# One weight piece per head: ScalarE, VectorE and GpSimd order in the attention stage of an eight-core kernel

## The chip, the cores and the metric

The kernel runs on the 8 cores of one Trainium2 chip. Each core works on its own share and nothing is exchanged. The metric is the device time of one execution in microseconds (us), which is that of the slowest core.

## What is computed

Four blocks in a row on x (4 x 512 x 512), each added to x with a tanh gate: a top-k graph block, a feed-forward block with a Hadamard rotation, an attention of 16 heads, and a second feed-forward block. The change touches the third and the weights of the fourth:

```
# third block, per head h of 16: an attention with rotated latent queries
q_hk   = (hidden_q @ Wq.T).reshape(B, S, H, K)
q_big  = apply_rope(einsum('bshk,hkq->bshq', q_hk, w_kc_q))
kv_r   = apply_rope(kv_c)
q_r    = einsum('bshq,hqr->bhsr', q_big, W_qr);  k_r = einsum('bld,hdr->bhlr', kv_r, W_kr)
attn   = softmax(einsum('bhsr,bhlr->bhsl', q_r, k_r))
ctx    = einsum('bhsd,hkd->bhsk', einsum('bhsl,bld->bhsd', attn, kv_r), w_kc_kv)
out    = ctx @ Wo.T
# fourth block: every weight is made ternary, from a mean of magnitudes
scale  = 1.0 / maximum(mean(abs(w)), EPS)
w_q    = clip(round(w * scale), -1, 1) / scale
```

## The kernel before

A core owns 256 of the 512 rows of one batch element. The program is written out by hand for each engine and ordered by semaphores; nothing is scheduled by a planner. The stages are front (first block), feed0 (second), attend (third) and feed1 (fourth).

**Slots.** The attention is a software pipeline over `SLOTS = range(-3, 17)`. In slot s TensorE runs, in this order: `second` of head s+2 (L1066), `turn` of head s, first half (transposes, L1097), `first` of head s+3 (L1052 to L1056), `turn` of s, second half, `third` of s+1 (L1074), `key` of s+2 (L1081), `context` of s (L1105 to L1109), `score` of s+1 (L1090, L1091), `latent` of s (L1115) and `output` of s-1 (L1123 to L1128). The other engines do what lies between:

- VectorE rotates head s+2 (`rotate_first`, `rotate_second` and `rotate_third`, L1281 to L1294, from PSUM into r1 and r2), with the low parts el of the turned probabilities in between (`low`, L1273). It makes woh, the high part of the output weights (`output_high`, a copy of 128x512, L1304), the low parts of qs and kl (L1333, L1308), the maxima (L1257), latl (L1343), and it scales the probabilities e (`scaled`, L1268).
- ScalarE copies eh (`high`, L1193), qk, qs, kh, wqh (L1200), cx and lat (L1240) out of PSUM and takes the exponentials e (`power`, L1180).
- GpSimd makes wql (`query_low`, L1355) and wol (`output_low`, L1360), the low parts of the weights, and adds the two rotated parts (`turned`, L1365). `third` of a head waits for its sum, and `output` for wol.

`key` of head s+2 takes the bank that the rotation reads, so it waits until the sixth product of head s+2 (L1294) is done.

**Weight pieces.** The weights of feed1 are 12 pieces of 1 MB (`PIECES`), made ternary while the attention runs. For each piece ScalarE sums the magnitudes (`magnitude`, L322), the means of pieces 0 to 7 and of 8 to 11 go over TensorE and VectorE (`mean_tensor`, `mean_vector`, in the slots of `MEANS1`), GpSimd scales and rounds (`round_piece`, L362), and ScalarE takes the sign (`sign_piece`, L369). In which slot each is done stands in the tables `MAGS1`, `ROUNDS1` and `SIGNS1`. Where a slot has two pieces of a kind, ScalarE does the first one between its two copies eh (L1217) and the last one at the slot's end (L1246):

```
        part = slice(-1, None) if last else slice(0, -1)
        for i in MAGS1.get(s, ())[part]:
            magnitude(e, w, K, 1, i)
        for i in SIGNS1.get(s, ())[part]:
            sign_piece(e, w, K, 1, i)
```

GpSimd does its roundings last in the slot, after a wait until the probabilities of the next head are scaled (L1379).

Of the kernel before, what the change touches and what calls it, by code (L numbers as in the profile page):

```python
# [25 lines left out]
NT = OWN // 128  # L26
# [3 lines left out]
NH = 16  # L30
PIECES = 12
# [882 lines left out]
def feed0_scalar(e, w, K):  # L914
    S_ = K.S
    w.wait_ge(S_["kvlow"], 1)
    e.activation(K.told[:, 3:4], K.magic[:], ACT.Silu).then_inc(S_["table"], 1)
    for t in range(NT):
        w.wait_ge(S_["xtr"], t + 1)
        e.activation(K.xth[:, t, :], feed0_bank(K, t)[:], ACT.Copy).then_inc(S_["xth"], 1)  # L920
    codes(e, w, K, 0, 0)
    for x in range(NX + 2):
        if x < NX:
            silu(e, w, K, 0, x)
        if x == 0:
            codes(e, w, K, 0, 1)
        y = x - 1
        if 0 <= y < NX:
            w.wait_ge(S_["utr"], y + 1)
            w.wait_ge(S_["uhad"], y - 1)  # L930
            e.activation(K.ut[:, y % 2, :], K.PS[6][:], ACT.Copy).then_inc(S_["ut"], 1)
        y = x - 2
        if 0 <= y < NX:
            w.wait_ge(S_["uhad"], y + 1)
            w.wait_ge(S_["utr"], y + 1)
            e.activation(K.u[:, y // 4, 512 * (y % 4):512 * (y % 4) + 512], K.PS[7][:], ACT.Copy).then_inc(S_["uev"], 1)
    for h in range(2):
        shift_scalar(e, w, K, 0, 0, h)
        whole_scalar(e, w, K, 0, 0, h)
    for h in range(2):  # L940
        columns(e, w, K, 0, 0, h)
    shift_scalar(e, w, K, 0, 1, 1)
    for h in range(2):
        columns(e, w, K, 0, 1, h)

# [81 lines left out]
def heads(h):  # L1027
    return 0 <= h < NH
# [132 lines left out]

MEANS1 = (3, 5)
MAGS1 = {-3: (0,), -2: (1,), -1: (2, 3), 0: (4, 5), 1: (6,), 2: (7, 8), 3: (9, 10), 4: (11,)}
ROUNDS1 = {4: (0,), 5: (1, 2), 6: (3,), 7: (4, 5), 8: (6, 7), 9: (8,), 10: (9,), 11: (10, 11)}
LATE = (-1, 0)
SIGNS1 = {s + 1: pieces for s, pieces in ROUNDS1.items()}


def attend_scalar(e, w, K):
    S_, PS = K.S, K.PS
# [6 lines left out]
        c = slice(x % 4, x % 4 + 1)  # L1179
        e.activation(K.e[:, t, :], PS[6 + t][:], ACT.Exp, bias=K.nm[:, c], accum_out=K.sm[:, c]).then_inc(S_["exp"], 1)  # L1180

    def weights(s, last):

        part = slice(-1, None) if last else slice(0, -1)
        for i in MAGS1.get(s, ())[part]:
            magnitude(e, w, K, 1, i)
        for i in SIGNS1.get(s, ())[part]:
            sign_piece(e, w, K, 1, i)

    def high(h, t):  # L1190
        w.wait_ge(S_["turn"], NT * h + t + 1)
# [17 lines left out]
    for t in range(NT):  # L1209
        w.wait_ge(S_["antr"], t + 1)  # L1210
        e.activation(K.hT[:, :, 128 * t:128 * t + 128], PS[6 + t][:].rearrange("p (k n) -> p k n", k=4), ACT.Copy).then_inc(S_["hT"], 1)
        if t == 0:
            key_high(0)
    for s in SLOTS:
        if heads(s):
            high(s, 0)
        weights(s, 0)  # L1217
        h = s + 3
        if heads(h):
            w.wait_ge(S_["first"], h + 1)  # L1220
# [4 lines left out]
        h = s + 1  # L1225
# [17 lines left out]
                power(s + 1, t)  # L1243
        if heads(s + 4) and s in LATE:
            query_high(s + 4)
        weights(s, 1)  # L1246


def attend_vector(e, w, dc, K):
# [65 lines left out]
        e.tensor_tensor(K.hTl[:, :, c], PS[6 + t][:].rearrange("p (k n) -> p k n", k=4), K.hT[:, :, c].bitcast(F32), ALU.subtract).then_inc(S_["hTl"], 1)  # L1315
    w.wait_ge(S_["d_tabs"], 16)
    for s in SLOTS:
        if heads(s + 2):
            rotate_first(s + 2)
            rotate_second(s + 2)  # L1320
# [3 lines left out]
            rotate_third(s + 2)  # L1324
        if heads(s):
            low(s, 1)
        for h in (s - 1, s):
            if heads(h) and (h == s - 1 < NH - 1 or h == s == NH - 1):
                output_high(h)
        h = s + 1  # L1330
        if heads(h):
            w.wait_ge(S_["qh"], h + 1)
# [17 lines left out]
def attend_gpsimd(e, w, K):  # L1350
    S_ = K.S
# [14 lines left out]

    query_low(0)
    for s in SLOTS:
        for h in (s - 1, s):
            if heads(h) and (h == s - 1 < NH - 1 or h == s == NH - 1):  # L1370
                output_low(h)
        if heads(s + 4) and s >= 0:
            query_low(s + 4)
        if heads(s + 2):
            turned(s + 2)
        if heads(s + 4) and s < 0:
            query_low(s + 4)
        for i in ROUNDS1.get(s, ()):
            w.wait_ge(S_["prob"], NT * (s + 2))  # L1379
            round_piece(e, w, K, 1, i)  # L1380

# [265 lines left out]
```

## Time and profile before

| what | value |
|---|---|
| median of 3 runs | 373.32 us (373.18 to 402.83) |
| the profiled execution, its own time | 373.42 us |
| span of its slowest core (core 6) | 371.6 us |
| spans of the eight cores | 368.7 to 371.6 us |
| busy in the span: TensorE, VectorE, ScalarE, GpSimd | 74%, 80%, 67%, 37% |
| the chain that ended last, by engine | TensorE 46%, VectorE 24%, ScalarE 12%, issue 11%, GpSimd 3% |

The span goes from the first to the last instruction of a core; the execution's own time is 1.8 us more. In the profile PE is TensorE, PEld its weight loads, DVE VectorE, ACT ScalarE, POOL GpSimd and SPq the queue that issues the transfers; L and a number is a line of the kernel before. Idle time in square brackets is what an engine stood still ahead of the row, with what released it. A row's duration can overlap the start of the next one on the same engine by some hundredths of a microsecond.

### The profile page before, as it was taken

To read this page: it belongs to the slowest core of one execution; us is meant where nothing else is said; L and a number is where in the kernel's file an instruction comes from. 1 tells how busy PE (TensorE), PEld (TensorE's weight loads), DVE (VectorE), ACT (ScalarE), POOL (GpSimd) and SP (SyncE) were. 2 spreads that over 40 slices of the span, in tenths; PEclk is the share of its full clock that TensorE was granted. 3 is DMA by queue.
4 is the path that set the end of the run, shared out by engine and by line. 5 is a ranking of instruction groups with operands and counts; after the bars stand their busy time and mean duration, and the time that the engine had idled before them with its cause. 6 is when DMAs were issued, how large, how long until landed. Compare 5 with 4: busy or idle time off the path is not lost.

```text
span 371.6 us, 4901 instructions; the slowest of 8 cores (368.7 to 371.6 us)
## 1 busy us (share of the span) xinstructions
PE 275.8 (74%) x1539; PEld 210.4 (57%) x1546; DVE 295.8 (80%) x858; ACT 247.9 (67%) x396; POOL 136.5 (37%) x117
## 2 busy tenths in 40 slices
PE   7302202018899669688899999999999998898974
PEld 5101101017676436567688888787788876696432
DVE  4899999999769987557778988887798877668761
ACT  2489999996265465467788776767866774422762
POOL 1015991900100001151534466767666833223000
PEclk9855555557999969999999999999999999999989
DMA  7999991000000699995433332233223110000001
GB/s 200 329 325 333 346 328 62 1 1 2 0 0 3 152 319 332 339 318 174 124 113 113 113 116 98 77 110 115 82 90 113 57 58 1 0 2 0 2 0 57
DMA packets 10090, 46.47 MB, mean 125 GB/s; under 512 B 1232, under 2 KB 1488, under 8 KB 6992
## 3 DMA queue, kind: packets, MB, share of 16 engines
q1 hardware_dynamic: 9776, 46.01, 38.7%
q8 instruction: 12, 0.20, 0.2%
q10 hardware_dynamic: 288, 0.14, 0.1%
q14 instruction: 14, 0.11, 0.1%
HBM read 45.63 MB, written 0.52 MB: 124 GB/s over the span
## 4 chain that ended last, share of the span: by engine, by line
PE 46%; DVE 24%; ACT 12%; issue 11%; POOL 3%; DMA 2%; SPq 0%; DVEq 0%; ACTq 0%
DVE marks L510 8%; PE ps L691 5%; PE ps L662 5%; PE ps L1074 4%; PE ps L1081 3%; PE ps L1066 3%; ACT e L1180 3%; PE ps L1097 3%; PE ps L1105 2%; POOL wf L362 2%; PE ps L1109 2%; PE ps L1106 2%; PE ps L1090 2%; PE ps L1115 2%; PE ps L1091 2%
## 5 line engine op out<-in xcount | busy, mean ns | idle before, releaser
L362 POOL TENSOR_SCALAR wf<-wf,winv 128x2048 f32<-128x2048 f32 x24 | 47.2, 1982 | 24.9 <-DVE winv L353 16.6
L510 DVE TENSOR_SCALAR_CACHE_REDUCE marks<-level,mid 128x512 bf16<-128x512 f32 x75 | 55.5, 741 | 0.7
L369 ACT ACTIVATE wb<-wf,nmagic 128x2048 bf16<-128x2048 f32 x24 | 47.8, 1996 | 2.5 <-POOL wf L362 2.5
L322 ACT ACTIVATE junk<-wf 128x2048 bf16<-128x2048 f32 x24 | 45.7, 1903 | 0.1
L339 PE MATMUL ps<-wsum,onesf 128*128 128x1 f32 x24 | 5.6, 355 | 45.8 <-ACT junk L322 45.8
L1360 POOL TENSOR_TENSOR wol<-rb,woh 128x512 fp32r<-128x512 f32 x15 | 19.5, 1300 | 54.3 <-DVE woh L1304 54.3
L377 PE MATMUL ps<-onesf 128*128 128x128 f32 x170 | 23.9, 305 | 19.9 <-DVE cc L572 18.8
L377 PEld LDWEIGHTS ps<-onesf 128*128 128x128 f32 x170 | 23.2, 219 | 20.6 <-DVE cc L572 18.9
L339 PEld LDWEIGHTS ps<-wsum,onesf 128*128 128x128 f32 x24 | 5.3, 328 | 46.8 <-ACT junk L322 46.8
L1273 DVE TENSOR_TENSOR el<-ps,eh 128x512 fp32r<-128x512 f32 x32 | 22.0, 690 | 12.2 <-ACT eh L1193 11.2
L1355 POOL TENSOR_TENSOR wql<-ra,wqh 128x512 fp32r<-128x512 f32 x16 | 20.6, 1287 | 29.6 <-ACT wqh L1200 29.3
L1365 POOL TENSOR_TENSOR r<-r,r 128x768 f32<-128x768 f32 x16 | 29.4, 1838 | 3.8 <-DVE r L1294 3.8
L662 PE MATMUL ps<-wb,xqt 128*128 128x512 bf16 x123 | 28.5, 379 | 2.1 <-ACT xqt L699 2.0
L1257 DVE TENSOR_REDUCE nm<-ps 128x1 f32<-128x512 f32 x32 | 20.6, 686 | 5.8 <-PE ps L1091 5.3
L1066 PE MATMUL ps<-qk,ra 128*128 128x256 f32 x96 | 23.6, 381 | 2.1 <-DVE r L1294 1.4
L1074 PE MATMUL ps<-r,rb 128*128 128x256 f32 x96 | 23.4, 380 | 0.6 <-issue 0.6
L1180 ACT ACTIVATE e<-ps,nm 128x512 f32<-128x512 f32 x32 | 21.6, 686 | 1.4 <-DVE nm L1257 1.4
L1105 PE MATMUL ps<-eh,kvh 128*128 128x256 f32 x64 | 20.4, 353 | 1.5 <-ACT eh L1193 1.3
L817 POOL TENSOR_SCALAR sc<-sc,gs 128x1 f32<-128x1 f32 x4 | 2.4, 600 | 51.9 <-DVE told L759 51.9
L1066 PEld LDWEIGHTS ps<-qk,ra 128*128 128x128 f32 x96 | 17.9, 189 | 5.7 <-ACT qk L1222 2.3
L1097 PE MATMUL ps<-CST,e 128*128 128x128 f32 x128 | 19.5, 276 | 2.0 <-DVE e L1268 2.0
L662 PEld LDWEIGHTS ps<-wb,xqt 128*128 128x128 bf16 x128 | 12.3, 98 | 14.8 <-issue 1.8
(237 smaller groups left out, 802.0 us busy)
## 6 DMA issues: line engine op xcount, KB each, us to landing
wf<-in_wff SPq DMA_DIRECT2D x24, 1024.0 KB, 20.2
ra<-in_wa SPq DMA_DIRECT2D x16, 512.0 KB, 4.2
rb<-in_wb SPq DMA_DIRECT2D x16, 512.0 KB, 4.0
tabs<-in_tabs SPq DMA_DIRECT2D x1, 768.0 KB, 24.9
X<-in_x SPq DMA_DIRECT2D x1, 512.0 KB, 6.8
ktab<-in_kvtabT SPq DMA_DIRECT2D x1, 512.0 KB, 27.7
kvtab<-in_kvtab SPq DMA_DIRECT2D x1, 512.0 KB, 27.3
out<-X SPq DMA_DIRECT2D x2, 256.0 KB, 2.6
```

The source lines that it names most:

```text
L322: e.activation(K.junk[:], K.wf[i][:], ACT.Abs, accum_out=K.wsum[o][:, i:i + 1]).then_inc(S_[f"mag{o}"], 1)
L362: e.tensor_scalar(K.wf[i][:], K.wf[i][:], K.winv[o][:, m:m + 1], MAGIC, ALU.mult, ALU.add).then_inc(S_[f"wround{o}"], 1)
L369: e.activation(K.wb[i][:], K.wf[i][:], ACT.Sign, bias=K.nmagic[:]).then_inc(S_[f"tern{o}"], 1)
L377: e.matmul(K.PS[bank][:, 0:128], K.onesf[:], K.onesf[:], start=True, stop=True)
L510: dc.inc(e.tensor_scalar(K.marks[:, t, :], K.level[:, t, :], K.mid[:, t:t + 1], None, ALU.is_lt, ALU.add, accum_out=K.cnt[:, t:t + 1]))
L662: m = e.matmul(bank[:], K.xqt[:, t, 128 * k:128 * k + 128], K.wb[first + k][:, 512 * n:512 * n + 512], start=k == 0, stop=k == 3)
L1066: m = e.matmul(bank, K.ra[h % RING_A][:, 512 + 128 * c:640 + 128 * c], K.qk[h % 2][:], start=True, stop=True)
L1074: m = e.matmul(PS[5][:, 0:OWN], K.rb[h % RING_B][:, 128 * c:128 * c + 128], K.r1[h % 2][:, c, :], start=c == 0, stop=c == 2)
L1097: m = e.transpose(PS[6 + t][:, 128 * c:128 * c + 128], K.e[:, t, 128 * c:128 * c + 128], K.ident)
L1105: e.matmul(PS[4][:, 0:OWN], K.kvh[:, c, :], K.eh[:, c, :], start=c == 0, stop=False)
L1180: e.activation(K.e[:, t, :], PS[6 + t][:], ACT.Exp, bias=K.nm[:, c], accum_out=K.sm[:, c]).then_inc(S_["exp"], 1)
L1365: e.tensor_tensor(K.r1[h % 2][:], K.r1[h % 2][:], K.r2[h % 2][:], ALU.add).then_inc(S_["radd"], 1)
```

## The change

The tables are replaced by rules that give each slot one piece: the magnitudes of pieces 0, 1 and 2 are done ahead of the slots (piece 0 still in feed0, 1 and 2 beside the copies hT), those of 3 to 11 in slots -3 to 5. Roundings stand in slots 3 to 14, signs of pieces 0 to 8 in slots 6 to 14, and the last three signs behind the last slot. ScalarE does all of this at the end of a slot. VectorE's copy woh of head s-1 moves from behind the second `low` to the head of the slot. GpSimd's order in a slot becomes: rounding, wol, the sum of the rotated parts, wql. The two means move from slots 3 and 5 to slots 2 and 6.

```
@@ feed0_scalar
     shift_scalar(e, w, K, 0, 1, 1)
+    magnitude(e, w, K, 1, 0)
     for h in range(2):
         columns(e, w, K, 0, 1, h)
@@ tables
-MEANS1 = (3, 5)
-MAGS1 = {-3: (0,), -2: (1,), -1: (2, 3), 0: (4, 5), 1: (6,), 2: (7, 8), 3: (9, 10), 4: (11,)}
-ROUNDS1 = {4: (0,), 5: (1, 2), 6: (3,), 7: (4, 5), 8: (6, 7), 9: (8,), 10: (9,), 11: (10, 11)}
+MEANS1 = (2, 6)
+AHEAD = 3
+MAGS1 = {i - 6: i for i in range(AHEAD, PIECES)}
+ROUNDS1 = {i + 3: i for i in range(PIECES)}
 LATE = (-1, 0)
-SIGNS1 = {s + 1: pieces for s, pieces in ROUNDS1.items()}
+SIGNS1 = {i + 6: i for i in range(PIECES - 3)}
@@ attend_scalar
         if t == 0:
             key_high(0)
+        magnitude(e, w, K, 1, 1 + t)
     for s in SLOTS:
         if heads(s):
             high(s, 0)
-        weights(s, 0)
...
-        weights(s, 1)
+        weights(s)
+    for i in range(PIECES - 3, PIECES):
+        sign_piece(e, w, K, 1, i)
@@ attend_vector
     for s in SLOTS:
+        if 0 <= s - 1 < NH - 1:
+            output_high(s - 1)
         if heads(s + 2):
             rotate_first(s + 2)
             rotate_second(s + 2)
...
         if heads(s):
             low(s, 1)
-        for h in (s - 1, s):
-            if heads(h) and (h == s - 1 < NH - 1 or h == s == NH - 1):
-                output_high(h)
+        if s == NH - 1:
+            output_high(s)
@@ attend_gpsimd
     for s in SLOTS:
+        if s - 1 in ROUNDS1:
+            w.wait_ge(S_["prob"], NT * (s + 1))
+            round_piece(e, w, K, 1, ROUNDS1[s - 1])
         for h in (s - 1, s):
             if heads(h) and (h == s - 1 < NH - 1 or h == s == NH - 1):
                 output_low(h)
-        if heads(s + 4) and s >= 0:
-            query_low(s + 4)
         if heads(s + 2):
             turned(s + 2)
-        if heads(s + 4) and s < 0:
+        if heads(s + 4):
             query_low(s + 4)
-        for i in ROUNDS1.get(s, ()):
-            w.wait_ge(S_["prob"], NT * (s + 2))
-            round_piece(e, w, K, 1, i)
```

GpSimd before, from the sum in slot 7 to the sum in slot 8: wf is a piece being rounded, r the rotated parts of a head.

```order
L1365 TENSOR_TENSOR r_139_187<-r_139_187,r_141_189 128x768
L362 TENSOR_SCALAR wf_56_104<-wf_56_104,winv_15_63 128x2048
L362 TENSOR_SCALAR wf_57_105<-wf_57_105,winv_15_63 128x2048
L1360 TENSOR_TENSOR wol_183<-rb_82_130,woh_182 128x512
L1355 TENSOR_TENSOR wql_181<-ra_76_124,wqh_180 128x512
L1365 TENSOR_TENSOR r_138_186<-r_138_186,r_140_188 128x768
```

GpSimd in the changed kernel, from the rounding of piece 4 to that of piece 5 (its line numbers are 4 higher):

```order
L362 TENSOR_SCALAR wf_56_104<-wf_56_104,winv_15_63 128x2048
L1364 TENSOR_TENSOR wol_183<-rb_82_130,woh_182 128x512
L1369 TENSOR_TENSOR r_138_186<-r_138_186,r_140_188 128x768
L1359 TENSOR_TENSOR wql_181<-ra_76_124,wqh_180 128x512
L362 TENSOR_SCALAR wf_57_105<-wf_57_105,winv_15_63 128x2048
```

One rounding stands between two slots in place of two, and the sum now stands ahead of wql.

VectorE before, in one slot of the attention from the last scaling of e to the low part of qs:

```order
L1268 TENSOR_SCALAR e_192<-e_192,ri_202 128x512
L1281 TENSOR_TENSOR r_138_186<-ps,tabs_98 128x512
L1285 TENSOR_TENSOR r_140_188<-ps,tabs_98 128x256
L1286 TENSOR_TENSOR r_140_188<-ps,tabs_98 128x256
L1273 TENSOR_TENSOR el_194<-ps,eh_193 128x4x128
L1292 TENSOR_TENSOR r_138_186<-ps,tabs_98 128x256
L1293 TENSOR_TENSOR r_140_188<-ps,tabs_98 64x256
L1294 TENSOR_TENSOR r_140_188<-ps,tabs_98 64x256
L1273 TENSOR_TENSOR el_194<-ps,eh_193 128x4x128
L1304 CAST woh_182<-rb_82_130 128x512
L1333 TENSOR_TENSOR qs_143_191<-ps,qs_143_191 64x256
```

VectorE in the changed kernel, the same stretch of the same slot up to the first low part:

```order
L1271 TENSOR_SCALAR e_192<-e_192,ri_202 128x512
L1307 CAST woh_182<-rb_82_130 128x512
L1284 TENSOR_TENSOR r_138_186<-ps,tabs_98 128x512
L1288 TENSOR_TENSOR r_140_188<-ps,tabs_98 128x256
L1289 TENSOR_TENSOR r_140_188<-ps,tabs_98 128x256
L1276 TENSOR_TENSOR el_194<-ps,eh_193 128x4x128
```

The copy woh stands between the scaling and the rotations, and no longer behind the second el.

ScalarE before, from the exponentials at the end of slot 14 to the first copy of feed1:

```order
L1180 ACTIVATE e_192,sm_201<-ps,nm_200 128x512 x2
L1193 ACTIVATE eh_193<-ps 128x4x128 x2
L1237 ACTIVATE cx_195<-ps 128x256
L1240 ACTIVATE lat_149_197<-ps 128x256
L1401 ACT_TABLE_LOAD
L1401 ACTIVATE told_57<-magic_58 128x1
L699 ACTIVATE xqt_164<-ps 128x512
```

ScalarE in the changed kernel, the same stretch:

```order
L1182 ACTIVATE e_192,sm_201<-ps,nm_200 128x512 x2
L369 ACTIVATE wb_72_120<-wf_60_108,nmagic_59 128x2048
L1194 ACTIVATE eh_193<-ps 128x4x128 x2
L1238 ACTIVATE cx_195<-ps 128x256
L1241 ACTIVATE lat_149_197<-ps 128x256
L369 ACTIVATE wb_73_121<-wf_61_109,nmagic_59 128x2048
L369 ACTIVATE wb_74_122<-wf_62_110,nmagic_59 128x2048
L369 ACTIVATE wb_75_123<-wf_63_111,nmagic_59 128x2048
L1403 ACT_TABLE_LOAD
L1403 ACTIVATE told_57<-magic_58 128x1
L699 ACTIVATE xqt_164<-ps 128x512
```

A sign (wb) now stands ahead of eh of the last head, as one does ahead of eh of head 14, and three stand between the last lat and the table load of feed1.

## Rows read from the trace of the kernel before

**Rows 1.** Windows between `key` and `key`: length, busy by engine (xcount), PEclk, DMA share, GB/s.

```profile
193.31:203.45 10.14, 10.14 (x60) 8.45 (x59) 8.71 (x18) 8.53 (x18) 4.34 (x3) 1.00 0.30 105
203.45:213.80 10.35, 10.35 (x61) 8.74 (x61) 9.12 (x22) 7.39 (x16) 4.32 (x3) 1.00 0.35 101
...
sum 114.57, PE 112.35 PEld 92.33 DVE 95.03 ACT 84.22 POOL 70.46; mean PE 10.21 PEld 8.39 DVE 8.64 ACT 7.66 POOL 6.41
```

**Rows 2.** Timeline of slot 5: start, duration, engine, line, out<-in [idle before it].

```profile
219.33 1.91 ACT L322 ACTIVATE junk<-wf 128x2048 bf16<-128x2048 f32 x1
219.68 0.49 DVE L1268 TENSOR_SCALAR e<-e,ri 128x512 f32<-128x512 f32 x1
220.26 2.00 POOL L362 TENSOR_SCALAR wf<-wf,winv 128x2048 f32<-128x2048 f32 x1 [1.03 <-DVE e L1268]
220.41 0.69 DVE L1281 TENSOR_TENSOR r<-ps,tabs 128x512 f32<-128x512 f32 x1 [0.24 <-PE ps L1066]
...
221.22 0.60 ACT L1193 ACTIVATE eh<-ps 128x512 fp32r<-128x512 f32 x1
221.34 0.41 DVE L1286 TENSOR_TENSOR r<-ps,tabs 128x256 f32<-128x256 f32 x1
221.85 0.69 DVE L1273 TENSOR_TENSOR el<-ps,eh 128x512 fp32r<-128x512 f32 x1
...
223.35 0.43 DVE L1294 TENSOR_TENSOR r<-ps,tabs 64x256 f32<-64x256 f32 x1
223.93 1.10 PE L1081 MATMUL ps<-kvT,ra 128*128 128x512 f32 x2
```

**Rows 3.** Timeline of slot 6, ahead of which GpSimd rounds two pieces.

```profile
232.65 2.00 ACT L369 ACTIVATE wb<-wf,nmagic 128x2048 bf16<-128x2048 f32 x1 [0.47 <-POOL wf L362]
...
235.44 0.69 DVE L1273 TENSOR_TENSOR el<-ps,eh 128x512 fp32r<-128x512 f32 x1 [1.30 <-ACT eh L1193]
236.04 0.42 DVE L1304 CAST woh<-rb 128x512 fp32r<-128x512 f32 x1
...
239.05 1.83 POOL L1365 TENSOR_TENSOR r<-r,r 128x768 f32<-128x768 f32 x1
239.92 1.24 DVE L1268 TENSOR_SCALAR e<-e,ri 128x512 f32<-128x512 f32 x1
```

**Rows 4.** Timeline of the start of slot 1.

```profile
178.70 1.30 POOL L1355 TENSOR_TENSOR wql<-ra,wqh 128x512 fp32r<-128x512 f32 x1 [9.36 <-ACT wqh L1200]
178.74 0.68 DVE L1281 TENSOR_TENSOR r<-ps,tabs 128x512 f32<-128x512 f32 x1
...
181.04 0.69 DVE L1273 TENSOR_TENSOR el<-ps,eh 128x512 fp32r<-128x512 f32 x1 [0.95 <-ACT eh L1193]
```

**Rows 5.** Timeline of slots 14 and 15, and the first copy of feed1.

```profile
312.75 0.69 ACT L1180 ACTIVATE e<-ps,nm 128x512 f32<-128x512 f32 x1
...
315.91 0.47 PE L1105 MATMUL ps<-eh,kvh 128*128 128x256 f32 x1
...
320.03 0.69 ACT L1180 ACTIVATE e<-ps,nm 128x512 f32<-128x512 f32 x1
...
321.61 1.26 ACT L1193 ACTIVATE eh<-ps 128x512 fp32r<-128x512 f32 x2 [0.80 <-PE ps L1097]
...
338.52 0.60 ACT L699 ACTIVATE xqt<-ps 128x512 bf16<-128x512 bf16 x1 [10.78 <-PE ps L649]
```

**Rows 6.** The first piece's transfer (issue, landing), and ScalarE ahead of the slots.

```profile
L291 SPq DMA_DIRECT2D wf<-in_wff x1: 644/644/644, 125.1 to 125.1; - x1
...
DMA to landing us min/median/max: 11.9/11.9/11.9
...
140.47 1.94 ACT L734 ACTIVATE uqt<-ps 128x1024 bf16<-128x1024 bf16 x2 [3.09 <-PE ps L679]
...
150.03 0.60 ACT L1211 ACTIVATE hT<-ps 128x512 fp32r<-128x512 f32 x1 [2.92 <-PE ps L1043]
...
153.23 0.38 ACT L1222 ACTIVATE qk<-ps 128x256 f32<-128x256 f32 x1 [2.61 <-PE ps L1056]
```

More of the change, by code:

```diff
@@ L1180, in power, with weights @@
         e.activation(K.e[:, t, :], PS[6 + t][:], ACT.Exp, bias=K.nm[:, c], accum_out=K.sm[:, c]).then_inc(S_["exp"], 1)
[L1182 to L1188, printed above, removed]
+    def weights(s):
+        if s in MAGS1:
+            magnitude(e, w, K, 1, MAGS1[s])
+        if s in SIGNS1:
+            sign_piece(e, w, K, 1, SIGNS1[s])
     def high(h, t):
```

## The prediction

> **What bounds the kernel now.** Read the page first: its own time is 373.42 us at a span of 371.6 us, and the median of the runs is 373.32 us, so the two are the same for this purpose. The chain that ended last runs over all engines, so no single busy share decides; the attention has to be read slot by slot. The windows do that [rows 1]. Cut from one `key` matmul to the next, slots 2 to 13 give eleven windows with a sum of 114.57 us. An undisturbed one lasts 10.14 us and TensorE is busy in all of it, at full clock. The two with a mean in them last 10.35 us.
>
> The timeline of an undisturbed slot shows what closes the loop [rows 2]. ScalarE takes its exponentials, then does a weight piece from 219.33 us, and only then the copy eh at 221.22 us. VectorE needs eh for el, which starts at 221.85 us, and behind el stand the last three products of the rotation. The last of them ends at 223.78 us, and `key` starts at 223.93 us. So a slot is a ring: key, context, score, latent, lat, exponentials, weight piece, eh, el, rotation, key. TensorE fills its part of it, and one weight piece is already in the ring. A slot can't get shorter than 10.14 us by taking a second piece away; it can only stop being longer.
>
> The longer slots have two causes in one place [rows 3]. ScalarE's middle sign at 232.65 us had waited 0.47 us for GpSimd's second rounding, and behind it the second eh is late, so that el waits 1.30 us. And GpSimd runs late for the rest of the slot: its sum r (1.83 us from 239.05 us) ends at 240.88 us, and VectorE's scaling of e, which lasts 0.49 us elsewhere [rows 2], takes 1.24 us and ends 0.28 us behind it. The two engines don't overlap there.
>
> The Trainium skill, page "SBUF — State Buffer", section "Who interferes with whom", says that a VectorE copy or tensor_scalar in its two-port modes and a GpSimd instruction shut each other out, for a whole instruction, and that issue order decides which waits. By this rule the trace agrees with the 0.28 us just read. It is the rule that speaks against this change, since woh is such a copy; what it would do is worked out as a rival.
>
> **The steady slots: a gain of 2.6 us.** Eleven windows of 10.14 us would be 111.5 us, so 3.0 us of the 114.57 us are excess [rows 1]. Of these, 2 x 0.21 = 0.4 us belong to the means, which move to other slots and stay. The remaining 2.6 us lie in the slots with two roundings or two signs. The change leaves no slot with two of either, and no weight piece in the middle of a slot. Left over are one magnitude or sign at the end, as in the slots that take 10.14 us now. GpSimd's sum is released by the last rotation at about 223.8 us and now comes ahead of wql, so both are done more than a microsecond ahead of the scaling. I take the whole 2.6 us; the ends are 0 and 3.0.
>
> **The copy woh in its new place: 0.** It lasts 0.42 us [rows 3]. The scaling ends at 220.17 us, so the copy ends by 220.59 us at the latest; the rotation that starts at 220.41 us now, behind 0.24 us of waiting for `second`, would start 0.1 to 0.2 us later. L1286 ends at 221.75 us and el starts at 221.85 us, when eh releases it [rows 2]: 0.10 us are free there, and some hundredths more because each of these rows starts before the last one has ended. The delay and the room are of one size. What comes through is between 0 and 0.1 us in each of 12 slots, so 0 to 1.2 us; I take 0, as eh releases el in the nearest row. Taking 0.42 us out of the middle of the slot gives nothing back: in undisturbed slots nothing waits there. wol, which waits for woh, gets earlier and isn't waited for.
>
> **Slot 1: a cost of 0.3 us.** Here wql of head 4 is released late, by the last wqh of slot 0, and runs from 178.70 to 180.00 us [rows 4]. The rotation starts at 178.74 us today, untouched, since it reads PSUM. The changed kernel has the copy woh of head 0 in just this place. If it fares as the scaling did [rows 3], it ends at 180.28 us, and the rotation starts there. The three rotation instructions take 1.3 us up to el (220.41 to 221.75 us in rows 2), so el starts at 181.6 us in place of 181.04 us. The cost lies between 0 (the copy is first) and 0.55 us; with starts 0.04 us apart I take 0.3.
>
> **Signs in slots 13 and 14: a cost of 1.3 us.** The last sign is in slot 12 now; the changed kernel has one at the end of slots 13 and 14 as well. In those slots TensorE has less to do, and nothing covers them [rows 5]. At the end of slot 13 the second exponential starts at 312.75 us and lets go at 313.4; a sign of 2.0 us brings the first eh to 315.3 and the end of the second, 1.1 us on, to 316.4 us. `context`, which needs both, starts at 315.91 us now: 0.5 us. At the end of slot 14 it is 320.03, 320.7, 322.6 and 323.7 us, against 322.87 us, where eh ends now: 0.8 us. Below, the ends are 0 (neither counts) and, above, 2 x 2.0 = 4.0 us (each sign in full).
>
> **The last three signs and the first three magnitudes: 0.** Three signs are 6.0 us, and ScalarE stands idle for 10.78 us ahead of the first copy of feed1 [rows 5]; if that cover weren't there, each would cost 2.0 us. A magnitude lasts 1.9 us [rows 2]. The first one needs its piece, issued at 125.1 us and landed 11.9 us later, at 137.0 us; the gap in front of the two copies uqt begins at 137.4 us and lasts 3.09 us. The second and third stand in gaps of 2.92 us (ahead of hT) and of 2.61 us (ahead of qk) [rows 6]. A late landing would put its lateness beyond 1.2 us on the path. The transfers' own conditions, `second`, `key` and wql for ra and `out` for rb, aren't moved past anything that is late, and the issuing queue has the same order.
>
> **Sum.** 373.4 - 2.6 + 0 + 0.3 + 1.3 + 0 = 372.4 us, 0.3% less than before. A measurement of this kernel tells a change of about 2% from none; this is well below that.
>
> **Rival 1: the rounding gets in ahead of the copy (slower).** The scaling of e releases GpSimd's rounding and, in the changed kernel, is also followed by woh. Today the rounding starts at 220.26 us, 0.09 us behind the end of the scaling, and lasts 2.0 us [rows 2]. It decides itself at that instant: if the copy isn't under way by 220.26 us, it ends 0.28 us behind the rounding, at 222.5 us, and the rotation starts 2.1 us later than now. About 0.1 us of that is free, and each of the ten slots 4 to 13 would be 2.0 us longer: 372.4 + 20 = 392 us. For it speaks that both want the same instant. Against it: the copy stands next in VectorE's own order and has no wait left, since `output` ended before `second`, on which the rotation waited.
>
> The section of the Trainium skill named above has this rule of issue order; if the copy issues first, the same rule makes the rounding wait 0.4 us, and nobody waits for the rounding.
>
> **Rival 2: woh isn't hidden.** VectorE's own sequence, not eh, sets el. Then 0.1 us, at worst the full 0.42 us, is paid in 12 slots: 373.6 to 377.4 us. For it speaks that the room is 0.10 us by the rows and the delay as much; against it, that the rotation itself waited 0.24 us.
>
> **Rival 3: the tail is free.** The signs of slots 13 and 14 hide and slot 1 costs nothing: 373.4 - 2.6 = 370.8 us. Against it stands the read of `context`, which waits for both eh.
>
> **How the numbers follow.** The forecast, at about 372.4 us, gets 0.70; rival 3 gets 0.08, rival 2 gets 0.14 and rival 1 gets 0.08. The range leaves rival 1 out and the costly part of rival 2. It reaches from 370.8 us, which is rival 3, to 374.4 us, which is the forecast with woh coming through at 0.1 us in 12 slots and the tail 0.8 us dearer. Faster by over 2% is 365.9 us or less, which would need the ring itself to get shorter: 0.01. Slower by over 2% is 380.8 us or more, which is rival 1: 0.08. Within 2%: 0.91.
>
> **What would show it.** Windows from `key` to `key` should be 10.1 to 10.2 us in slots 2 to 13 but for two of 10.35 us, in slots 2 and 6. The scaling of e should be 0.49 us in every slot, and the sum r on GpSimd should end before the next scaling. `context` of slots 14 and 15 should start behind eh, with a sign in front of it. The copy woh should take 0.42 us everywhere but in slot 1. A copy woh of 2 us and more in slots 4 to 15 would be rival 1; el starting right behind L1286 with no wait for eh, in windows of 10.25 us and more, would be rival 2; windows that stay at 10.7 us would mean that two weight pieces in a slot weren't what made them long.

## The result and the profile after

| what | before | after |
|---|---|---|
| median of 22 executions each, same chip | 373.44 us | 371.37 us |
| lowest | 371.86 us | 370.77 us |
| the profiled execution, its own time | 373.42 us | 370.77 us |
| span of its slowest core | 371.6 us (core 6) | 369.0 us (core 3) |

The ratio is 0.9948, with a 95% interval from 0.9937 to 0.9960: 1.9 us less, where the prediction had 1.0 us less. Both are inside 2%, to which it gave 0.91. In some executions the cores of one die are held at a lower clock throughout: these count in the medians of the table, and are left out, as such cores are, of the ratio and of all that follows.

The chain that ended last, by engine, in the page of the changed kernel:

```profile
PE 52%; DVE 25%; ACT 11%; issue 8%; DMA 2%; POOL 1%; SPq 0%; DVEq 0%; ACTq 0%
```

TensorE had 46% and "issue" 11% of it before: more of the chain is now TensorE's own work. The line numbers of the changed kernel are a few higher: `key` L1082, the rotation L1284 to L1297, woh L1307, el L1276, the scaling L1271, GpSimd's sum L1369, wol L1364, wql L1359.

**The slots.** Windows of the changed kernel, core 3, from `key` to `key` in slots 2 to 13; the columns are those of [rows 1]:

```profile
193.94:204.29 10.35, 10.35 (x61) 8.74 (x61) 8.75 (x22) 6.98 (x14) 4.42 (x4) 1.00 0.32 101
204.29:214.43 10.14, 10.14 (x59) 8.53 (x59) 8.27 (x19) 6.97 (x14) 6.47 (x5) 1.00 0.38 103
...
234.70:245.05 10.35, 10.35 (x62) 8.74 (x61) 8.75 (x22) 6.97 (x13) 6.46 (x5) 1.00 0.33 104
...
sum 111.90, PE 110.51 PEld 92.75 DVE 91.93 ACT 76.07 POOL 67.67; mean PE 10.05 PEld 8.43 DVE 8.36 ACT 6.92 POOL 6.15
```

The sum was 114.57 us [rows 1] and is 111.90 us, 2.67 us less. Nine windows take 10.12 to 10.14 us and the two with a mean 10.35 us. Before, four windows were longer than that, at 10.55 to 11.24 us; they begin in slots 6, 8, 9 and 12, those with two signs, ahead of which GpSimd rounds two pieces.

**The copy.** Timeline of the changed kernel where [rows 2] stood:

```profile
219.96 1.91 ACT L322 ACTIVATE junk<-wf 128x2048 bf16<-128x2048 f32 x1
...
220.31 0.49 DVE L1271 TENSOR_SCALAR e<-e,ri 128x512 f32<-128x512 f32 x1
220.71 0.42 DVE L1307 CAST woh<-rb 128x512 fp32r<-128x512 f32 x1
220.89 2.10 POOL L362 TENSOR_SCALAR wf<-wf,winv 128x2048 f32<-128x2048 f32 x1 [2.85 <-DVE e L1271]
221.04 0.68 DVE L1284 TENSOR_TENSOR r<-ps,tabs 128x512 f32<-128x512 f32 x1
...
222.49 0.69 DVE L1276 TENSOR_TENSOR el<-ps,eh 128x512 fp32r<-128x512 f32 x1
```

From the scaling to the rotation it is 0.73 us (220.31 to 221.04), as it was (219.68 to 220.41 in [rows 2]). The copy fills the 0.24 us that the rotation used to wait for `second`, and the overlap of row ends. The copy was there first, and the row of the rounding behind it is only a little longer, 2.10 us where it was 2.00. el starts 2.18 us behind the scaling; before it was 2.17.

**Slot 1.** The place of [rows 4] in the changed kernel:

```profile
178.99 1.29 POOL L1359 TENSOR_TENSOR wql<-ra,wqh 128x512 fp32r<-128x512 f32 x1 [4.48 <-ACT wqh L1201]
179.02 1.54 DVE L1307 CAST woh<-rb 128x512 fp32r<-128x512 f32 x1
180.49 0.68 DVE L1284 TENSOR_TENSOR r<-ps,tabs 128x512 f32<-128x512 f32 x1
...
183.81 1.10 PE L1082 MATMUL ps<-kvT,ra 128*128 128x512 f32 x2 [0.99 <-DVE r L1297]
```

wql comes 0.03 us ahead of the copy and ends at 180.28 us. The copy ends at 180.56 us, 0.28 us behind. It lasts 1.54 us in place of 0.42, and `key` of slot 1 waits for the rotation behind it. From `key` of slot 0 to that of slot 1 it is 11.06 us; before it was 10.80.

**The tail.** ScalarE and TensorE in slots 14 and 15 of the changed kernel, where [rows 5] stood:

```profile
311.38 2.00 ACT L369 ACTIVATE wb<-wf,nmagic 128x2048 bf16<-128x2048 f32 x1
...
313.27 1.08 ACT L1194 ACTIVATE eh<-ps 128x512 fp32r<-128x512 f32 x2
...
314.41 0.39 PE L1106 MATMUL ps<-eh,kvh 128*128 128x256 f32 x1 [0.19 <-ACT eh L1194]
...
319.12 2.00 ACT L369 ACTIVATE wb<-wf,nmagic 128x2048 bf16<-128x2048 f32 x1
...
321.01 1.08 ACT L1194 ACTIVATE eh<-ps 128x512 fp32r<-128x512 f32 x2
...
322.15 0.39 PE L1106 MATMUL ps<-eh,kvh 128*128 128x256 f32 x1 [1.49 <-ACT eh L1194]
...
337.71 0.60 ACT L699 ACTIVATE xqt<-ps 128x512 bf16<-128x512 bf16 x1 [5.08 <-PE ps L649]
```

A sign stands ahead of eh in both slots, and `context` waits for eh. From `key` of slot 13 to the first xqt it is 31.87 us (305.84 to 337.71); before it was 30.64 us (307.88 to 338.52). That is 1.23 us more. The last three signs fit in front of xqt, where ScalarE still waits 5.08 us.

**The part that was not forecast: feed1.** From xqt on the two kernels are the same code. Here are TensorE's rows there on the slowest core, of the changed kernel (core 3):

```profile
355.01 0.62 PE L679 MATMUL ps<-identb,ub 128*128 128x128 bf16 x8 [0.99 <-ACT ub L727]
355.92 3.63 PE L691 MATMUL ps<-wb,uqt 128*128 128x512 bf16 x16 [0.29 <-ACT uqt L734]
```

And of the kernel before (core 6), the same two rows, then its windows:

```profile
355.81 0.62 PE L679 MATMUL ps<-identb,ub 128*128 128x128 bf16 x8 [0.99 <-ACT ub L727]
356.72 5.31 PE L691 MATMUL ps<-wb,uqt 128*128 128x512 bf16 x16 [0.29 <-ACT uqt L734]
```

```profile
352.00:357.00 5.00, 2.98 (x25) 1.55 (x24) 4.20 (x7) 5.00 (x7) 0.00 (x0) 1.00 0.00 0
...
358.00:359.00 1.00, 1.00 (x4) 0.42 (x3) 0.97 (x3) 0.92 (x1) 0.48 (x1) 0.50 0.00 0
359.00:360.00 1.00, 1.00 (x4) 0.34 (x3) 0.65 (x2) 0.00 (x0) 0.00 (x0) 0.50 0.00 0
```

And the windows of the changed kernel (core 3) over the same work:

```profile
351.00:356.00 5.00, 2.97 (x25) 1.55 (x24) 4.24 (x6) 5.00 (x7) 0.00 (x0) 1.00 0.00 0
...
357.00:358.00 1.00, 1.00 (x6) 0.49 (x5) 0.97 (x2) 1.00 (x1) 0.68 (x1) 1.00 0.00 0
```

The waits are the same to the hundredth. The 16 matmuls behind them take 5.31 us before and 3.63 us after. The windows say why: the granted clock is 0.50, the lower level (1.2 GHz), in the kernel before, behind five microseconds in which TensorE was busy for 2.98. In the changed kernel it stays at 1.00, the full 2.4 GHz, behind five microseconds with 2.97 of them busy. From the first xqt to the start of the last addition (L827) it takes 27.06 or 27.07 us on every core of the changed kernel. Before, it takes that on cores 0, 3 and 7, and 28.6 to 28.8 us on the other five, core 6 among them.

So the two profiled executions differ, from slowest core to slowest core, as follows. Up to `key` of slot 0: +0.29 us (within the 2 us by which the cores of one execution differ there). Slots 0 to 2: +0.34. Slots 2 to 13: -2.67. To xqt: +1.23. Feed1: -1.68. The sum is -2.49 us, of 2.6 us between the spans; most of the rest lies behind the last addition, which takes 4.37 us to the end on core 6 before and 4.20 us on core 3 after.

### The profile page after: what moved, and what is told of

It is laid out like the page before. It is cut to its first block, busy times and chain, and to the rows that moved or that the text cites. A ratio compares the mean times of both kernels' runs of the same rounds, so it can differ in the third digit from the quotient of the medians.

```text
span 369.0 us, 4912 instructions; the slowest of 8 cores (368.0 to 369.0 us)
## 1 busy us (share of the span) xinstructions
PE 273.8 (74%) x1546; PEld 210.5 (57%) x1546; DVE 294.0 (80%) x858; ACT 249.5 (68%) x396; POOL 137.8 (37%) x117
## 4 chain that ended last, share of the span: by engine, by line
PE 52%; DVE 25%; ACT 11%; issue 8%; DMA 2%; POOL 1%; SPq 0%; DVEq 0%; ACTq 0%
DVE marks L510 9%; PE ps L662 5%; PE ps L691 5%; PE ps L1082 4%; PE ps L1067 4%; PE ps L1075 4%; PE ps L1098 3%; PE ps L1106 2%; PE ps L1110 2%; PE ps L1107 2%; PE ps L1116 2%; PE ps L1091 2%; DMA X<-in_x 2%; PE ps L1092 2%; PE ps L1057 2%
## 5 line engine op out<-in xcount | busy, mean ns | idle before, releaser
L362 POOL TENSOR_SCALAR wf<-wf,winv 128x2048 f32<-128x2048 f32 x24 | 48.6, 2033 | 56.3 <-DVE e L1271 39.7
L1369 POOL TENSOR_TENSOR r<-r,r 128x768 f32<-128x768 f32 x16 | 29.2, 1824 | 15.3 <-DVE r L1297 15.3
L1359 POOL TENSOR_TENSOR wql<-ra,wqh 128x512 fp32r<-128x512 f32 x16 | 20.6, 1288 | 30.8 <-ACT wqh L1201 30.8
L662 PE MATMUL ps<-wb,xqt 128*128 128x512 bf16 x128 | 29.3, 379 | 1.6 <-ACT xqt L699 1.6
L1276 DVE TENSOR_TENSOR el<-ps,eh 128x512 fp32r<-128x512 f32 x32 | 21.9, 690 | 5.3 <-ACT eh L1194 3.7
L1106 PE MATMUL ps<-eh,kvh 128*128 128x256 f32 x64 | 21.7, 373 | 1.7 <-ACT eh L1194 1.7
L1364 POOL TENSOR_TENSOR wol<-rb,woh 128x512 fp32r<-128x512 f32 x15 | 19.2, 1281 | 6.9 <-DVE woh L1307 6.9
```

Of the source, the lines that this page charges most:

```text
L362: e.tensor_scalar(K.wf[i][:], K.wf[i][:], K.winv[o][:, m:m + 1], MAGIC, ALU.mult, ALU.add).then_inc(S_[f"wround{o}"], 1)
L662: m = e.matmul(bank[:], K.xqt[:, t, 128 * k:128 * k + 128], K.wb[first + k][:, 512 * n:512 * n + 512], start=k == 0, stop=k == 3)
L1106: e.matmul(PS[4][:, 0:OWN], K.kvh[:, c, :], K.eh[:, c, :], start=c == 0, stop=False)
L1276: e.tensor_tensor(K.el[:, :, c], PS[6 + t][:].rearrange("p (c n) -> p c n", c=CT), K.eh[:, :, c].bitcast(F32), ALU.subtract).then_inc(S_[" ...
L1369: e.tensor_tensor(K.r1[h % 2][:], K.r1[h % 2][:], K.r2[h % 2][:], ALU.add).then_inc(S_["radd"], 1)
```

## The experiments

The theory (A): the tables, one weight piece in a slot, shorten the slots; the new orders on VectorE and GpSimd bring nothing of their own; slot 1 and the two signs of slots 13 and 14 cost 0.3 and 1.2 us. Its rivals: the order is what shortens the slots; or the copy is one step from a disaster. Diffs are against the changed kernel unless said otherwise.

**Only the tables.** VectorE and GpSimd keep the order of before.

```
@@ attend_vector
-        if 0 <= s - 1 < NH - 1:
-            output_high(s - 1)
...
+        for h in (s - 1, s):
+            if heads(h) and (h == s - 1 < NH - 1 or h == s == NH - 1):
+                output_high(h)
@@ attend_gpsimd
-        if s - 1 in ROUNDS1:
-            w.wait_ge(S_["prob"], NT * (s + 1))
-            round_piece(e, w, K, 1, ROUNDS1[s - 1])
...
+        if heads(s + 4) and s >= 0:
+            query_low(s + 4)
         if heads(s + 2):
             turned(s + 2)
-        if heads(s + 4):
+        if heads(s + 4) and s < 0:
             query_low(s + 4)
+        if s in ROUNDS1:
+            w.wait_ge(S_["prob"], NT * (s + 2))
+            round_piece(e, w, K, 1, ROUNDS1[s])
```

> Only the one-piece-per-slot rules of the change (ScalarE, the means, one rounding per slot); the copy woh and GpSimd's order as in the kernel before. Theory A (the gain lies in having no second weight piece in a slot): all windows from key to key in slots 2 to 13 are 10.1 to 10.2 us but for two of 10.35 us, slot 1 costs nothing, the tail costs 1.2 us as in the changed kernel; the time is 0.3 us below that of the changed kernel (371.4 us), 371.1 us. Rival B (the new order on GpSimd and VectorE is what removes the late scaling of e): with a rounding in every slot GpSimd stays late, the scaling takes 0.8 us and more in most slots, windows are 10.3 us and more, and the time is 372.5 us or more.

Measured: 370.67, 371.08, 372.25 and 372.36 us. Slots 2 to 13 on the slowest core, in three windows:

```profile
sum 111.94, PE 110.55 PEld 92.72 DVE 92.97 ACT 76.11 POOL 66.94; mean PE 36.85 PEld 30.91 DVE 30.99 ACT 25.37 POOL 22.32
```

111.94 us against 111.90: in the steady slots the tables alone do all of it, and slot 1 costs nothing (10.79 us). But the expectation had the tail as in the changed kernel, and there it missed: from `key` of slot 13 to xqt it is 32.18 to 32.20 us on the five cores that keep their clock, not 31.87. What makes the 0.3 us is shown by the run with the copy alone moved back, below.

**Only the orders.** `attend_vector` and `attend_gpsimd` of the changed kernel in the kernel before, with its tables and its ScalarE; both roundings of a slot stand at the head of the next.

```
@@ attend_gpsimd
-        if s - 1 in ROUNDS1:
+        for i in ROUNDS1.get(s - 1, ()):
```

> The kernel before with its own tables (two pieces in some slots), and only the new order on GpSimd and VectorE. Theory A: ScalarE's middle sign still waits for the second rounding and el for the second eh, so the long windows stay at 10.5 us and more, though the scaling of e is 0.49 us everywhere; slot 1 costs 0.4 us more; the eleven windows sum to 113.5 to 114.5 us and the time is within 0.7 us of the kernel before. Rival B (the late scaling made the windows long): the windows fall to 10.2 us and the sum to 112 us.

Measured on core 3, slots 2 to 13, one of the longer windows and the sum:

```profile
232.80:243.38 10.58, 10.40 (x60) 8.44 (x59) 8.39 (x19) 7.97 (x16) 8.07 (x7) 1.00 0.30 101
...
sum 113.68, PE 111.58 PEld 92.41 DVE 92.04 ACT 84.31 POOL 71.11; mean PE 10.14 PEld 8.40 DVE 8.37 ACT 7.66 POOL 6.46
```

The orders alone give 0.9 us of the 2.67: every scaling of e now lasts 0.49 us, since the sum r comes earlier. Four windows stay at 10.57 or 10.58 us, those that begin in slots 6, 8, 9 and 12. With one piece in a slot there is nothing left for them to mend. The two gains are not added to each other: they are the same microsecond twice. Slot 1 is 11.06 us here as well, so its cost belongs to the order. The one execution took 371.75 us; the spans of its cores have a median of 369.4 us, those of the kernel before, measured beside it, of 370.8 us. These 1.4 us are more than the 0.7 us that the expectation allowed, and more than the windows give; in part it is the clock, of which more below: 2 of its 20 cores have a mean of 0.888 or less, and 11 of the 28 beside it.

**The copy woh alone back in its old place**, GpSimd's new order kept.

```
-        if 0 <= s - 1 < NH - 1:
-            output_high(s - 1)
...
-        if s == NH - 1:
-            output_high(s)
+        for h in (s - 1, s):
+            if heads(h) and (h == s - 1 < NH - 1 or h == s == NH - 1):
+                output_high(h)
```

> The changed kernel with the copy woh back behind the second el; GpSimd's new order kept, so that the sum r and wql stand behind wol and wait for the copy. Theory A: the copy's new place gives nothing in the steady slots and costs 0.35 us in slot 1, so 371.0 us, with the window of slot 1 back at 10.8 us in place of 11.06 us. Rival B: the sum and wql end 1.2 us later, run into the scaling of e (over 0.8 us in most slots), and the time is 372.5 us or more.

Measured: 370.75 and 370.89 us; slot 1 takes 10.66 us in place of 11.06, and the windows of slots 2 to 13 are unchanged. But from `key` of slot 13 to xqt it takes 32.17 to 32.21 us on the cores that keep their clock, 0.33 us more than the 31.87 of the changed kernel. Slot 14 on its slowest core (core 2):

```profile
314.72 0.42 DVE L1307 CAST woh<-rb 128x512 fp32r<-128x512 f32 x1
...
315.17 0.43 DVE L1336 TENSOR_TENSOR qs<-ps,qs 64x256 fp32r<-64x256 f32 x1
...
315.99 0.40 PE L1092 MATMUL ps<-kl,qs 128*128 128x512 f32 x1
```

The sign has made eh and el late here, and the copy stands between el and the low part of qs, for which `score` waits. This matmul of `score` starts 1.97 us behind the start of `context` (314.02 us); in the changed kernel it starts 1.77 us behind it (316.18 and 314.41 us on core 3). So the new place of the copy is worth nothing in the steady slots, costs 0.40 us in slot 1 and gives 0.33 us in the tail, where the signs of slots 13 and 14 are; by the stages, it costs 0.07 us in all.

**The copy one instruction later**, so that the rounding is under way first.

```
         if heads(s + 2):
             rotate_first(s + 2)
+        if 0 <= s - 1 < NH - 1:
+            output_high(s - 1)
+        if heads(s + 2):
             rotate_second(s + 2)
```

> The changed kernel with the copy woh one instruction later, behind the first rotation product, so that GpSimd's rounding is under way when it is issued. If the two shut each other out for a whole instruction: the copy takes 1.5 us and more in slots 4 to 13, each of these ten windows is 1.3 us longer (the copy ends 0.28 us behind the rounding, at 222.5 us in the times of slot 5, in place of leaving el free at 221.85 us), and the time is about 371.4 + 13 = 384 us. If they only share bandwidth: the copy takes 0.5 to 0.8 us, and the time is 371 to 374 us.

Measured: 384.75 to 385.24 us. Timeline of one slot (core 1), and its window:

```profile
232.63 1.99 POOL L362 TENSOR_SCALAR wf<-wf,winv 128x2048 f32<-128x2048 f32 x1 [2.85 <-DVE e L1271]
232.77 0.69 DVE L1284 TENSOR_TENSOR r<-ps,tabs 128x512 f32<-128x512 f32 x1 [0.24 <-PE ps L1067]
233.38 1.52 DVE L1307 CAST woh<-rb 128x512 fp32r<-128x512 f32 x1
...
234.82 0.41 DVE L1288 TENSOR_TENSOR r<-ps,tabs 128x256 f32<-128x256 f32 x1
```

```profile
226.16:237.54 11.38, 10.17 (x58) 8.53 (x59) 9.37 (x19) 6.97 (x14) 6.38 (x5) 1.00 0.29 92
```

The rotation's first product, out of PSUM, runs beside the rounding at its usual 0.69 us; the copy waits until the rounding ends at 234.62 us and ends 0.28 us behind it. This window is 1.24 us longer, and the eleven of slots 2 to 13, ten of them with a rounding, take 124.5 us in place of 111.9. This is the mechanism of the prediction's rival 1, at the price that this position gives it. The page "SBUF — State Buffer" of the Trainium skill, section "Who interferes with whom", says that whoever issues first has the shared ports for its whole instruction; for the copy these rows agree, with 0.42 us where it is first and 1.52 us where it is not. Where the copy is first they show less than the section says: the rounding begins with 0.24 us of the copy still to come (220.89 and 221.13 us), and its row is 0.10 us longer.

**Both costs taken back.** woh(0) in its old place, and five signs behind the last slot.

```
-        if 0 <= s - 1 < NH - 1:
+        if 0 < s - 1 < NH - 1:
...
-        if s == NH - 1:
-            output_high(s)
+        if s in (1, NH - 1):
+            output_high(s if s > 1 else 0)
...
-SIGNS1 = {i + 6: i for i in range(PIECES - 3)}
+SIGNS1 = {i + 6: i for i in range(PIECES - 5)}
...
-    for i in range(PIECES - 3, PIECES):
+    for i in range(PIECES - 5, PIECES):
```

> The changed kernel with the copy woh of head 0 alone in its old place, and with the signs of pieces 7 and 8 behind the last slot too (five signs there, 9.6 us, and the table load end at about 335.2 us in this kernel's times, where the first copy of feed1 is needed at 336.4 us). Theory A: slot 1 gives back 0.35 us and the tail 1.25 us: 371.4 - 1.6 = 369.8 us. If the signs in slots 13 and 14 cost nothing: 371.0 us. If five signs don't fit ahead of feed1: above 370.5 us, with ScalarE's first copy of feed1 not waiting for TensorE.

Measured: 368.70, 370.27, 371.08 and 371.45 us. ScalarE at the end of the attention, in the profile of 368.70 us:

```profile
323.16 9.56 ACT L369 ACTIVATE wb<-wf,nmagic 128x2048 bf16<-128x2048 f32 x5
332.74 1.28 ACT L1403 ACT_TABLE_LOAD   x1
335.57 0.60 ACT L699 ACTIVATE xqt<-ps 128x512 bf16<-128x512 bf16 x1 [1.33 <-PE ps L649]
```

Five signs still leave 1.33 us. From `key` of slot 13 it is 30.64 us to xqt, so the 1.23 us are back; slot 1 is 10.66 us. But the slower three of the four executions have cores with the lower clock in them (mean 0.887 or 0.888), each some 2 us longer than its neighbours.

**The clock in feed1.** Could its drop be kept away by work for TensorE in the three waits ahead of it? `keep_warm` multiplies ones into a bank that nobody reads.

```
@@ feed1_tensor
     for t in range(NT):
+        if t == 0:
+            keep_warm(e, K, 8, 6)
         back(e, w, K, 1, t, 0)
+        if t == 0:
+            keep_warm(e, K, 8, 6)
         back(e, w, K, 1, t, 1)
+        if t == 0:
+            keep_warm(e, K, 5, 6)
         down(e, w, K, 1, t)
```

In the kernel before:

> The kernel before, with 8, 8 and 5 matmuls of 128x128 that nobody reads put into TensorE's two waits for ub and its wait for uqt in feed1 (t = 0). Theory A2 (the last stage of feed1 takes 27.8 us from the first xqt to the end of the last residual, and 29.4 us where TensorE's clock falls to its lower level behind those waits, as it did on 5 of 8 cores of the kernel before): no core shows the lower clock in that stage, and all take 27.8 to 28.0 us; the time is 0.5 to 1.5 us below that of the kernel before. Rival: the fall doesn't hang on those waits; some cores still take 29.4 us and the time is that of the kernel before or above.

In the changed kernel:

> The changed kernel with the same matmuls. Theory A2: the cores that took 370.3 us and more in some of its executions, with a mean clock of 0.883, are gone; the time is 371.4 less up to 0.5 us, so about 371.1 us. Rival: no difference in clock or spread.

With both costs taken back:

> The kernel with woh of head 0 in its old place and five signs behind the last slot, and with the matmuls in the waits of feed1. Theory: the sum of both, 369.8 less up to 0.5 us, 369.0 to 369.8 us. If the five signs crowd feed1, 370.5 us.

Measured: for the first, the spans of its cores have a median of 371.6 us, against 370.8 us for those of the kernel before measured beside it; 373.12 and 373.58 us for the second; 371.18 to 371.56 us for the third. TensorE in the second (core 6):

```profile
352.27 1.95 PE L377 MATMUL ps<-onesf 128*128 128x128 f32 x16
354.05 0.61 PE L679 MATMUL ps<-identb,ub 128*128 128x128 bf16 x8
354.50 2.00 PE L377 MATMUL ps<-onesf 128*128 128x128 f32 x16
356.34 0.61 PE L679 MATMUL ps<-identb,ub 128*128 128x128 bf16 x8
356.78 1.33 PE L377 MATMUL ps<-onesf 128*128 128x128 f32 x10
```

In the profiles of all three no core drops its clock in feed1. But xqt to the last addition takes 29.31 us on each of their cores, not 27.06. One multiplication is two passes of 0.12 us, so the fill is 2.0, 2.0 and 1.3 us long, in waits of 0.75, 0.99 and 0.29 us. It costs 2.25 us on every core to save 1.7 us on some. All three expected times missed, though the drop in feed1 went as expected. A fill of half the length was not tried.

**Whose is the clock drop?** Four kernels on one chip: the changed one again; the five signs alone behind the last slot; woh(0) alone in its old place; both.

> The changed kernel itself, unchanged, beside the three that follow. What is open: of the cores so far, those of the kernel before showed the lower TensorE clock of the feed-forward part in 18 of 50, those of the changed kernel in 7 of 172, those of the version with both edits taken back at its two ends (copy woh(0) at its old place, five signs behind the last slot) in 11 of 50, and each such core takes about 2.2 us more. Theory K: the share belongs to the kernel; here about 1 core in 25 and 371.2 to 371.5 us. Rival C: it belongs to the chip or the hour; then all four kernels of this call show the same share, whatever it is, and the kernel before shows it as well.

> Only the five signs that the change puts into slots 13 and 14 go back behind the last slot; everything else as in the changed kernel. Price of the signs by the traces: 1.23 us, so from the key of slot 13 to the first read of xqt 30.64 us in place of 31.87, and 370.0 us where no core drops its clock. Theory K: the share of cores with the lower clock is that of the version with both edits (1 in 5) if it is the tail that brings it. Rival C: as in the changed kernel of the same call. A third theory, that the signs are hidden behind the waits there, expects 371.2 us.

> Only copy woh(0) goes back to its old place; everything else as in the changed kernel. Window of slot 1 10.66 us in place of 11.06, so 370.9 us where no core drops its clock, and 31.87 us from the key of slot 13 to the first read of xqt. Theory K: share of cores with the lower clock 1 in 25 if the tail brings it. Rival C: as in the changed kernel of the same call.

> Both edits again, for a ratio against the kernel before. Both savings by the traces, 0.40 and 1.23 us: 369.7 us where no core drops its clock, a ratio of 0.990 against the kernel before; 371.9 us, and a ratio of 0.996, where one does in most executions. Theory K: 1 core in 5 with the lower clock, so about 371.0 as the median. Rival C: as in the changed kernel of the same call, so 369.7 as the median if that is 371.3.

Measured: 370.76, 370.96, 371.44 for the changed kernel; 369.05, 369.48, 369.50, 371.07, 371.28 with the signs moved; 370.82, 371.28, 371.67 with woh(0) moved; 370.81 with both. The kernel before has one execution here, 375.22 us, too few for a ratio. The spans of the cores have medians of 370.1 us for it, 368.6 us for the changed kernel, 366.8 us with the signs moved, 368.0 us with woh(0) moved and 366.5 us with both. Moving the signs saves the 1.23 us: xqt comes 30.61 to 30.64 us behind `key` of slot 13. The third theory of the expectation, that the signs are hidden, falls. Slot 1 with woh(0) moved is 10.66 us.

The share of cores with a mean clock of 0.888 or less was 1 in 48 and 3 in 52 with signs in slots 13 and 14, 6 in 46 and 9 in 46 without. Over all runs of the kernels in the table below it is 14 of 350 with them, 26 of 142 with the five signs behind the last slot, 27 of 86 in the kernel before and 2 of 20 with the orders only. The mean is a rough mark (core 1 of the profile before dropped at a mean of 0.892). The traces show the drop itself, core by core:

| cores | drop in slot 15 | drop in feed1 |
|---|---|---|
| signs in slots 13 and 14 (changed kernel twice, tables only, woh back, woh(0) back): 38 | 10 | 0 |
| none there (before, orders only, signs moved, both twice): 36 | 0 | 7 |

Five of the seven are cores of one execution, that of the kernel before. Two versions with the signs stand outside the table. With the fills, two of eight cores drop in slot 15. With the copy one instruction later, five of eight drop in slot 14, four of them again in slot 15, and the fifth again in feed1 (28.69 us from xqt to the last addition): the signs do not rule that drop out.

Core 0 in the profile of the changed kernel is one of the ten. Its windows, behind the 1.49 us for which `context` waits:

```profile
316.00:319.00 3.00, 2.25 (x13) 1.26 (x11) 2.04 (x6) 3.00 (x5) 0.87 (x1) 1.00 0.00 0
319.00:321.00 2.00, 0.77 (x4) 0.77 (x5) 1.28 (x3) 1.18 (x3) 2.00 (x2) 0.83 0.00 0
321.00:322.00 1.00, 1.00 (x6) 1.00 (x6) 0.73 (x2) 0.00 (x0) 0.64 (x2) 0.50 0.00 0
```

That core needs 33.13 us from `key` of slot 13 to xqt, 1.26 us more than core 3. It had reached that `key` 1.92 us earlier and isn't the slowest. All ten cores of this kind had reached it at 303.3 to 304.5 us, the early end; the 28 others at 304.0 us or later. Of the four kernels on one chip, the two with the signs have 4 of 100 cores at the lower mean and the two without 15 of 92. By rival C all four would have had one share; theory K fits better. The cores of one execution need not be independent of each other, so the counts are weaker than they look.

## Why the prediction came out as it did

**Right, by its own steps.**
- Steady slots: 2.6 us forecast, 2.67 measured. The reason holds too: the tables alone give 2.63. The prediction had named two causes, late signs and the late sum r; the orders-only run shows that the second, taken away by itself, is worth 0.9 us. Nor is it a cost everywhere: before, the scaling at the end of slot 2 took 1.09 us too, in a window of 10.14 us.
- The copy in the steady slots: 0 forecast. The row to trust was the 0.24 us of waiting ahead of the rotation, not the 0.10 us ahead of el; rival 2 falls. Moving it back changes no window of slots 2 to 13.
- Slot 1: 0.3 forecast, 0.34 measured against before over slots 0 to 2, by the mechanism that the prediction gave, down to the 0.28 us. Moving the copy back gives 0.40 us.
- The tail: 0.5 + 0.8 forecast, 0.54 + 0.72 in the traces (`key` of slot 13 to `context` 8.57 us where it was 8.03, from there to the next 7.74 where it was 7.02) and 1.23 up to xqt. Rival 3 falls. The size is partly luck: see the copy in the tail, below.
- Last signs and first magnitudes: 0 forecast. The last signs leave 5.08 us of idle time. From the first copy hT to `key` of slot 0 it is 26.80 us in both kernels, so the two magnitudes there cost nothing. For the one in feed0 no cost shows: from the first xqt of feed0 to its last addition the cores take 46.95 to 48.37 us before and 47.10 to 48.37 us after.
- Rival 1 did not come: in every slot with a rounding the copy started 0.18 or 0.19 us ahead of it. Its mechanism is real, and one instruction later it is paid. Its price was given for the copy in front of the rotation, 2.0 us; behind the first product it was 1.24. That the rounding would wait 0.4 us behind the copy was too much: its row is 0.10 us longer.

**Missed: a term of the sum.** The prediction started from 373.4 us and let everything behind xqt stand as it was. The kernel before spent 1.68 us there on the lower clock, on its slowest core, and the changed kernel did not: 371.4 us measured against 372.4. By the stages, a core that drops in neither kernel gains 2.67 - 0.34 - 1.23 = 1.1 us, which is the forecast. Cores with a mean clock of 0.888 or less are 27 of 86 in the kernel before and 8 of 220 in the changed one, so with eight cores most executions of the first have such a core and most of the second have none. The lower clock was in the windows of the kernel before; that they weren't read behind the last slot is the step that failed.

**Missed: the copy in the tail.** The prediction said that taking the 0.42 us out of the middle of a slot gives nothing back, which it had read in undisturbed slots. In slots 14 and 15, with el late behind a sign, it gives 0.33 us. The signs alone cost 1.56 us (32.19 against 30.63 us with the tables only) where 1.3 was forecast, and the two misses cancel to the 1.23 us measured. That the sum of the tail came out right is luck to that extent.

**Left open.** Why the changed kernel drops less often in feed1 is not shown. The signs in slots 13 and 14 go with fewer drops there, on 38 against 36 cores, and with some in slot 15 instead. That they cause it through the waits that they make in slots 14 and 15 is only argued: 28 of the 38 cores had the same waits and dropped in neither place, and one core of the copy-later version dropped both there and in feed1. The orders-only kernel has no signs there and still only 2 of 20 cores at the lower mean, a small sample that does not fit well. The page "TensorE: Matmul & The Clock Gate" of the Trainium skill, section "Part 1: The HAM clock gate", calls the gate's own timing free-running, so that one kernel comes out differently from run to run; that the cores of one execution drop or don't behind equal waits agrees with it (five of eight in the profile before).

**The better version.** Both costs taken back gives 368.70 us at best, 2.1 us under the best of the changed kernel, in a single execution. Over its five, and the five with only the signs moved, the median is 370.5 us, with six of the ten above 370.2 us because of dropped cores; the changed kernel has 371.4 us. Measured beside each other, the version with only the signs moved has a median of 369.5 us in five executions and the changed kernel 371.0 us in three. What is saved in slots is partly given back in feed1.

## What to carry to other kernels

When a change takes time out of one stage, read the granted clock of the stages that it doesn't touch, core by core, before taking their time as fixed: here that was 1.7 us, more than the 1.1 us that the edits gave in the stages that they touch. When work of one slot is doubled and that of another is none, try to spread it before reordering anything; here the reordering was worth 0.9 us alone and nothing on top in the steady slots. A cost read in undisturbed slots need not be that of slots where something else is late: the same copy was worth nothing in the one and 0.33 us in the other. And see which comes first, a copy between SBUF tensors on VectorE or GpSimd's long instruction: one place in the order was worth 14 us here, and the margin was 0.18 us.

## What the runs showed of the hardware

- VectorE's copy and a GpSimd instruction shut each other out at unequal prices. Behind a running GpSimd instruction the copy of 0.42 us took 1.52 us and ended 0.28 us after it. A GpSimd rounding that begins 0.18 us into the copy took 2.10 us in place of 2.00. The products out of PSUM were not touched (0.69 us beside the rounding).
- Equal waits on TensorE (0.74 or 0.75, 0.99 and 0.29 us) were followed by the lower clock on five of eight cores of one execution, and by the full clock on three.
- 16 bf16 matmuls of 512 columns, most of them at the lower clock, took 5.31 us against 3.63 us. Ahead of both TensorE was busy for 2.98 of five microseconds before, and for 2.97 after.
